# Reordering the second attention and the time mixing of a two-layer decoder on eight cores

## The diff under test

In the attention, TensorE projects the values of the first sequence before it projects queries and keys, as soon as the first sequence's normalised input is there, with one `keep_clock` product in front instead of three. At its end the output product of head 13 goes between the value weighings of heads 14 and 15; the last head's output product takes both sequences' high terms first and its low term when that is there; VectorE makes the low half of output weight 14 two reads later, and ScalarE takes head 13's high half before output weight 15's.

In the time mixing, TensorE puts the keys of a tile into both exponents before it waits for the running maximum; the denominators start with the weighted sum and both denominators and both numerators come ahead of the residuals. VectorE no longer makes the second tile's `den` (`weigh(1)`); GpSimd does. VectorE takes both reciprocals before both divisions. Several `keep_clock` products go.

In the last layer both residuals come right behind the transposes, and the second sequence's base product stands between the two transposes of the routed inputs.

```diff
--- before.py
+++ after.py
@@ -1279,11 +1279,13 @@
 
     def act_last(act):
 
-        for k in range(N - 2, N):
-            exponentials(act, k)
-            o_high(act, k)
-        for k in range(N - 3, N):
-            head_high(act, k)
+        exponentials(act, N - 2)
+        o_high(act, N - 2)
+        exponentials(act, N - 1)
+        head_high(act, N - 3)
+        o_high(act, N - 1)
+        head_high(act, N - 2)
+        head_high(act, N - 1)
 
     def greatest(dve, k):
         dve.wait_ge(scored, k + 1)
@@ -1327,12 +1329,12 @@
         greatest(dve, k + 1)
         invert(dve, k)
         o_multiply(dve, k + 1)
-        o_low(dve, k)
         values_read(dve, k + 1)
         invert(dve, k + 1)
         turned_read(dve, k)
         head_low(dve, k - 1)
         turned_read(dve, k + 1)
+        o_low(dve, k)
         head_low(dve, k)
         o_low(dve, k + 1)
         head_low(dve, k + 1)
@@ -1349,7 +1351,7 @@
                             (lambda: pe.wait_ge(ln["lo_done"], ln["lows"](s + 1))) if k == a == 0 else None)
         last.then_inc(projected, 1)
 
-    def project_values(pe, i):
+    def project_values(pe, i, wait_low=None):
         if not inside(i):
             return
         c, b = divmod(i, B)
@@ -1358,13 +1360,14 @@
             pe.wait_ge(v_done, i)
         halves(nc, v_ps[:, b * V2:(b + 1) * V2],
                [lambda dt: XTh[:, dt, tokens(b)], lambda dt: XTl[:, dt, tokens(b)]],
-               [lambda dt: wv_hi[:, c % 2, dt, :], lambda dt: wv_lo[:, c % 2, dt, :]], DT).then_inc(v_projected, 1)
+               [lambda dt: wv_hi[:, c % 2, dt, :], lambda dt: wv_lo[:, c % 2, dt, :]], DT, wait_low).then_inc(v_projected, 1)
 
     def pe_first(pe):
+        pe.wait_ge(ln["hi_done"], s * B + 1)
+        project_values(pe, 0, lambda: pe.wait_ge(ln["lo_done"], ln["lows"](s) + 1))
         pe.wait_ge(ln["hi_done"], (s + 1) * B)
         project(pe, 0)
         project(pe, 1)
-        project_values(pe, 0)
         pe.wait_ge(bo_done, 2)
         for b in range(B):
             ln["residual"](out_ps[b][:, 0:D], b)
@@ -1404,10 +1407,24 @@
             terms = ((head_hi, o_hi), (head_hi, o_lo), (head_lo, o_hi))
             for at, (hd, o) in enumerate(terms):
                 last = nc.tensor.matmul(out_ps[b][:, 0:D], hd[:, k % RING, tokens(b)], o[:, k % RING, :],
-                                        start=False, stop=(k == N - 1 and at == 2))
-
-            if b == B - 1 or k == N - 1:
+                                        start=False, stop=False)
+
+            if b == B - 1:
                 last.then_inc(multiplied, 1)
+
+    def output_last(pe):
+
+        k = N - 1
+        pe.wait_ge(hi_done, k + 1)
+        pe.wait_ge(olo_done, k + 1)
+        for b in range(B):
+            for o in (o_hi, o_lo):
+                nc.tensor.matmul(out_ps[b][:, 0:D], head_hi[:, k % RING, tokens(b)], o[:, k % RING, :],
+                                 start=False, stop=False)
+        pe.wait_ge(lo_done, k + 1)
+        for b in range(B):
+            nc.tensor.matmul(out_ps[b][:, 0:D], head_lo[:, k % RING, tokens(b)], o_hi[:, k % RING, :],
+                             start=False, stop=True).then_inc(multiplied, 1)
 
     def pe(pe, k):
 
@@ -1433,10 +1450,10 @@
         turn(pe, k)
         turn(pe, k + 1)
         weigh_values(pe, k)
+        output(pe, k - 1)
         weigh_values(pe, k + 1)
-        output(pe, k - 1)
         output(pe, k)
-        output(pe, k + 1)
+        output_last(pe)
 
     return dict(steps=N - 2, heads=N, act_last=act_last, dve_last=dve_last, pe_last=pe_last, sync_bias=sync_bias,
                 sync=sync, sync_out=sync_out, w_multiply=w_multiply, w_high=w_high,
@@ -1599,11 +1616,18 @@
             pool.wait_ge(scanned, 2 * ct + 2)
             tt(num[:, ct, :, :], e_out[:, ct, 0, :, :], aa[:, ct, :, 0:T], ALU.mult).then_inc(num_done[ct], 1)
 
+        def weigh(ct):
+            pool.wait_ge(exped, exped_at("out_sum", ct))
+            pool.wait_ge(scanned, 2 * ct + 1)
+            tt(den[:, ct, :, :], e_out[:, ct, 0, :, :], bb[:, ct, :, 0:T], ALU.mult).then_inc(den_done[ct], 1)
+
         next_weighted(0)
         next_weighted(1)
-        for ct in range(DT):
-            value_out(ct)
-            sum_out(ct)
+        value_out(0)
+        weigh(1)
+        sum_out(0)
+        value_out(1)
+        sum_out(1)
 
     def dve(dve):
         tt = nc.vector.tensor_tensor
@@ -1651,34 +1675,32 @@
         weigh(0)
         scan_bb(1)
         scan_aa(1)
-        weigh(1)
         invert(0)
+        invert(1)
         divide(0)
-        invert(1)
         divide(1)
 
-    def pe_new_exponents(pe, ct):
+    def pe_keys(pe, ct):
+
+        if ct == 0:
+            pe.wait_ge(ln["hi_done"], (s + 1) * B)
+        for ps in (new_ps[ct], out_ps[ct]):
+            nc.tensor.matmul(ps[:, 0:BT].rearrange("p (b t) -> p b t", b=B), ident[:, :], k_of(ct), start=True, stop=False)
+
+    def pe_exponents_of(pe, ct):
 
         if ct == 0:
             pe.wait_ge(minus_done, 1)
         pe.wait_ge(pp_done, ct + 1)
-        out = new_ps[ct][:, 0:BT].rearrange("p (b t) -> p b t", b=B)
-        nc.tensor.matmul(out, ident[:, :], k_of(ct), start=True, stop=False)
-        nc.tensor.matmul(out, minus_ident, pp[:, ct, :, 1:T + 1], start=False, stop=True).then_inc(pe_exponents, 1)
-
-    def pe_out_exponents(pe, ct):
-
-        out = out_ps[ct][:, 0:BT].rearrange("p (b t) -> p b t", b=B)
-        nc.tensor.matmul(out, ident[:, :], k_of(ct), start=True, stop=False)
-        nc.tensor.matmul(out, minus_ident, pp[:, ct, :, 0:T], start=False, stop=True).then_inc(pe_exponents, 1)
-
-    def pe_denominator_first(pe, ct):
-        pe.wait_ge(exped, exped_at("out_value", ct))
-        nc.tensor.matmul(den_ps[ct][:, 0:BT], ident[:, :], flat(e_out[:, ct, 1, :, :]), start=True, stop=False)
+        for ps, t in ((new_ps[ct], 1), (out_ps[ct], 0)):
+            nc.tensor.matmul(ps[:, 0:BT].rearrange("p (b t) -> p b t", b=B), minus_ident, pp[:, ct, :, t:t + T],
+                             start=False, stop=True).then_inc(pe_exponents, 1)
 
     def pe_denominator(pe, ct):
         pe.wait_ge(den_done[ct], 1)
-        nc.tensor.matmul(den_ps[ct][:, 0:BT], ident[:, :], flat(den[:, ct, :, :]), start=False, stop=True)\
+        nc.tensor.matmul(den_ps[ct][:, 0:BT], ident[:, :], flat(den[:, ct, :, :]), start=True, stop=False)
+        pe.wait_ge(exped, exped_at("out_value", ct))
+        nc.tensor.matmul(den_ps[ct][:, 0:BT], ident[:, :], flat(e_out[:, ct, 1, :, :]), start=False, stop=True)\
             .then_inc(den_done[ct], 1)
 
     def pe_numerator(pe, ct):
@@ -1702,8 +1724,8 @@
 
...
@@ -1813,11 +1835,10 @@
         pe.wait_ge(whi_done, 2)
         narrow(0)
         narrow(1)
-        ln["residual"](sum_ps[1][:, 0:D], 1, start=False)
         base(0)
         turn(0)
+        base(1)
         turn(1)
-        base(1)
         delta(0)
         delta(1)
 
@@ -1825,8 +1846,7 @@
 
         for b in range(B):
             ln["pe"](pe, s, b)
-            if b == 0:
-                ln["residual"](sum_ps[b][:, 0:D], b, start=False)
+            ln["residual"](sum_ps[b][:, 0:D], b, start=False)
 
     return dict(sync=sync, act_weights=act_weights, dve_weights=dve_weights, act=act, pe_bias=pe_bias,
                            pe_turn_normalised=pe_turn_normalised,
@@ -2169,7 +2189,7 @@
             keep_clock(8)
             for b in range(B):
                 ln["pe"](pe, LN_MOE0, b)
-            keep_clock(3)
+            keep_clock(1)
             a1["pe_first"](pe)
             for k in range(a1["steps"]):
                 a1["pe"](pe, k)
@@ -2178,24 +2198,20 @@
             for b in range(B):
                 ln["pe"](pe, LN_ATTN1, b)
 
-            keep_clock(6)
+            keep_clock(2)
             for ct in range(DT):
-                k1["pe_new_exponents"](pe, ct)
-                k1["pe_out_exponents"](pe, ct)
-            k1["pe_denominator_first"](pe, 0)
+                k1["pe_keys"](pe, ct)
+                k1["pe_exponents_of"](pe, ct)
             k1["pe_denominator"](pe, 0)
+            k1["pe_denominator"](pe, 1)
             k1["pe_numerator"](pe, 0)
-            k1["pe_denominator_first"](pe, 1)
-            k1["pe_denominator"](pe, 1)
+            k1["pe_numerator"](pe, 1)
             k1["pe_residual"](pe)
             k1["pe_turn"](pe, 0)
-            k1["pe_numerator"](pe, 1)
-            keep_clock(3)
             k1["pe_turn"](pe, 1)
             f1["pe_bias"](pe)
             keep_clock(5)
             f1["pe_turn_normalised"](pe)
-            keep_clock(1)
             f1["pe"](pe)
 
 
```

More of the change, by code:

```diff
@@ L1704, in wkv1 @@
                 pool=pool,
-                dve=dve, pe_residual=pe_residual, pe_new_exponents=pe_new_exponents, pe_out_exponents=pe_out_exponents,
-                pe_denominator_first=pe_denominator_first, pe_denominator=pe_denominator,
+                dve=dve, pe_residual=pe_residual, pe_keys=pe_keys, pe_exponents_of=pe_exponents_of,
+                pe_denominator=pe_denominator,
```

## What the kernel has to compute

```python
x = layernorm(x + L1_attn(x))          # 16 heads of 128, weights = codes * scales
x = layernorm(x + wkv(x, ctx))         # time mixing: a recurrence over 128 tokens, per channel
x = layernorm(x + L1_ffn(x))           # base matmul + one of 8 low-rank experts per token

# L1_attn: q, k, v = x @ (codes * scales) + bias; softmax(q k / sqrt(128)) v, @ wo, + bo
# wkv, per token t:
ww = u + k; q = max(pp, ww)
y = (exp(pp - q) * aa + exp(ww - q) * v) / (exp(pp - q) * bb + exp(ww - q))
# then pp, aa, bb are carried on with decay w
```

## Baseline

| what | value |
|---|---|
| time, median of 3 runs | 208.47 us (208.19 to 208.74) |
| profiled execution: its time | 209.35 us |
| profiled execution: span of its slowest core (core 1) | 207.6 us |
| spans of the 8 cores | 204.2 to 207.6 us |
| busy, share of the span | PE 92%, PEld 82%, DVE 76%, POOL 55%, ACT 53% |
| chain that ended last, by engine | PE 71%, DVE 12%, DMA 6%, issue 4%, POOL 3%, ACT 2% |
| granted TensorE clock, core 1 | 0.988 of full |

### Profiler output for the unedited kernel

One profiled execution on the slowest core, in us unless ns is written; L12 is line 12 of the kernel. 1 busy time (PEld: TensorE's weight loads), 2 busy tenths in 40 slices (PEclk: granted clock), 3 DMA queues, 4 the chain that ended last, 5 costly groups with the idle time before them and its releaser, 6 DMA issues.

```text
span 207.6 us, 4171 instructions; the slowest of 8 cores (204.2 to 207.6 us)
## 1 busy us (share of the span) xinstructions
PE 192.0 (92%) x1374; PEld 170.1 (82%) x1374; DVE 157.0 (76%) x386; ACT 110.7 (53%) x367; POOL 113.9 (55%) x126
## 2 busy tenths in 40 slices
PE   7599999989979999999998999999999998899991
PEld 7566666567869899999988989999899997876890
DVE  0267999794378486968678799799899878679854
ACT  2019698967450654173605878857677764145020
POOL 3159776846741758469513575587567782116202
PEclk9799999999999999999999999999999999999998
DMA  6970699500998942956900738968978100000001
GB/s 129 263 198 8 125 238 300 199 3 0 231 253 240 337 139 54 247 162 185 270 0 3 211 84 205 277 204 257 301 234 275 36 5 2 0 0 3 0 0 51
DMA packets 18423, 29.74 MB, mean 143 GB/s; under 512 B 2753, under 2 KB 7394, under 8 KB 18402
## 3 DMA queue, kind: packets, MB, share of 16 engines
q1 hardware_dynamic: 18402, 29.47, 50.5%
HBM read 29.18 MB, written 0.29 MB: 142 GB/s over the span
## 4 chain that ended last, share of the span: by engine, by line
PE 71%; DVE 12%; DMA 6%; issue 4%; POOL 3%; ACT 2%; SPq 1%; POOLq 0%; DVEq 0%
PE scores L92 18%; PE bank L350 5%; PE scores L493 5%; PE bank L1009 5%; PE bank L1406 4%; PE scores L81 3%; DMA a_w_raw<-in_a_w 3%; DMA p_w<-in_a_w 3%; PE bank L756 3%; PE scores L1908 2%; PE scores L1377 2%; PE bank L1396 2%; PE scores L714 2%; PE scores L485 2%; PE scores L1009 2%
## 5 line engine op out<-in xcount | busy, mean ns | idle before, releaser
L425 ACT ACTIVATE a_probs<-scores,a_negmax 128x128 f32<-128x128 f32 x64 | 22.6, 380 | 4.3 <-DVE a_negmax L432 4.3
L188 POOL TENSOR_TENSOR ln_rstd<-ln_var_eps,minus_half 128x1 f32<-128x1 f32 x12 | 6.6, 552 | 31.4 <-DVE ln_var_eps L136 31.4
L1168 POOL TENSOR_TENSOR a_w_lo<-a_w_full,a_w_hi 128x512 fp32r<-128x512 f32 x16 | 21.2, 1325 | 4.5 <-ACT a_w_hi L1158 4.5
L852 POOL TENSOR_TENSOR m_w_lo<-m_w_raw,m_w_hi 128x1024 fp32r<-128x1024 f32 x8 | 19.0, 2377 | 8.2 <-ACT m_w_hi L844 7.7
L1240 POOL TENSOR_TENSOR a_normed<-a_probs,a_recip 128x256 f32<-128x256 f32 x16 | 11.4, 710 | 19.5 <-DVE a_recip L1301 19.4
L415 POOL TENSOR_TENSOR a_scaled<-a_probs,a_factor 128x1024 f32<-128x1024 f32 x8 | 17.5, 2182 | 6.0 <-DVE a_factor L462 6.0
L1261 ACT ACTIVATE a_probs<-scores,a_negmax 128x128 f32<-128x128 f32 x32 | 11.5, 366 | 16.0 <-DVE a_negmax L1290 16.0
L1143 DVE TENSOR_TENSOR a_w_full<-a_w_raw 128x512 f32<-128x512 f32 x16 | 16.3, 1019 | 1.5 <-DMA a_w_raw<-in_a_w 1.5
L1908 PE MATMUL scores<-ones 128*128 128x128 f32 x100 | 14.7, 298 | 1.1 <-DVE ones L2058 1.1
L1908 PEld LDWEIGHTS scores<-ones 128*128 128x128 f32 x100 | 13.6, 211 | 1.5 <-DVE ones L2058 1.1
L350 PE MATMUL bank<-p_xT,p_w 128*128 128x128 f32 x80 | 12.7, 314 | 2.3 <-DMA p_w<-in_a_w 2.3
(11 more groups left out here) (267 smaller groups left out, 621.7 us busy)
## 6 DMA issues: line engine op xcount, KB each, us to landing
a_w_raw<-in_a_w SPq DMA_DIRECT2D x16, 512.0 KB, 6.2
m_w_raw<-in_m_w SPq DMA_DIRECT2D x8, 512.0 KB, 5.9
a_wv_raw<-in_a_wv SPq DMA_DIRECT2D x8, 512.0 KB, 7.1
a_o_raw<-in_a_wo SPq DMA_DIRECT2D x16, 256.0 KB, 4.5
c_toep<-c_rows_dram SPq DMA_DIRECT2D x1, 2048.0 KB, 13.6
m_w_down<-in_m_down SPq DMA_DIRECT2D x8, 256.0 KB, 5.4
p_w<-in_a_w SPq DMA_DIRECT2D x5, 256.0 KB, 6.1
n_wo<-in_a_wo SPq DMA_DIRECT2D x1, 512.0 KB, 4.3
```

The costliest lines, as they stand in the source:

```text
L425: nc.scalar.activation(probs[:, k % 3, r, :], s_all[k % 2][:, r * T:(r + 1) * T], ACT.Exp, bias=negmax[:, k % 2, r:r + 1], accum_out=sums[ ...
L852: nc.gpsimd.tensor_tensor(w_lo[:, e % RING, :, :], w_raw[:, e % RAW, :, :], w_hi[:, e % RING, :, :].bitcast(F32), ALU.subtract).then_inc(w ...
L1168: nc.gpsimd.tensor_tensor(w_lo[:, h % RING, :, :], w_full[:, h % 2, :, :], w_hi[:, h % RING, :, :].bitcast(F32), ALU.subtract).then_inc(wl ...
```

## Measured

Run time went down by 0.58%.

The changed kernel took 207.91 us (median of 20 runs, 206.82 to 210.24), the kernel before 209.12 us (median of 20). The ratio is 0.9942 with a 95% interval of 0.9916 to 0.9969: 0.58% faster, about 1.2 us (0.65 to 1.75). The profiled execution took 209.56 us, on its slowest core a span of 207.8 us.

A forecast was written before the change was run, and what follows sets the result against it. The prediction took a chain of dependent work between engines as the bound, throughput bounding only the attention's middle. Gains of 0.2 + 0.6 + 0.9 + 0.5 = 2.2 us gave 206.2 us, range 205.3 to 207.4.

The forecast's parts named there:

- Entry: Start of the attention: moving the values' projection (0.71 us) off the chain brings first scores about 0.45 us earlier; 0.2 counted.
- The doubt that a later weight transfer swallows part of an entry gain: Attention, 25 us after its start: the chain passes a weight transfer of 6.87 us, which may absorb part of the 0.45 us.
- Attention's end: End of the attention: output weight 14's low half leaves the chain and head 13's output fills a wait; worth 0.6 us.
- The mechanism of the low half: End of the attention: output weight 14's low half, 0.62 us on the chain, goes behind last reciprocal, normalisation, turn and weighing.
- the output of head 13 moves into the wait for the last head's halves: End of the attention: TensorE does head 13's output product while waiting for the last head's halves; part of the 0.6 us.
- Time mixing: Time mixing stage: second weighing on GpSimd, divisions behind both reciprocals, keys taken early; together worth 0.9 us.
- VectorE's second weighing of 0.79 us: Time mixing: it stands directly ahead of two reciprocals that set the stage's end; on GpSimd, the first can start at once.
- The keys taken early: Time mixing: putting the keys into the exponents ahead of the wait for the running maximum gives 0.1 us.
- at no cost: Time mixing: VectorE's divisions can move behind both reciprocals without losing time.
- Last layer: Last layer: residual (0.64 us busy) leaves the narrow-to-base stretch, second base product fills the routing wait, 0.1 lost; worth 0.5 us.
- The way to the other side: Last 15 us: TensorE's clock falls, products estimated at 3 us take twice as long, giving 209.3 us; slower had chance 0.05.

## Afterwards

### Why the prediction was right and wrong

The direction was right and the size was not: 2.2 us of gain were forecast, the ratio gives 1.2 us (0.65 to 1.75) and the stages 1.41 us. The measured 207.91 us lies above the forecast's 205.3 to 207.4 us for two reasons. About 0.8 us is the forecast's own error, step by step below. About 0.65 us is the starting point: the kernel before took 208.47 us in the three runs that the forecast started from, and 209.12 us in the twenty that stand beside the changed kernel's. Either alone would have left the time inside the range (207.0 and 206.9 us); together they give 207.6, and the last 0.3 us lie within the interval of the measurement.

The main cause of the gain is the shortening of the three dependent stages behind the weight transfers: the attention's end by 0.41 us, the time mixing by 0.70 us, the last layer by 0.49 us, on every core alike. Of the 0.8 us that the stages fall short of the forecast, 0.39 belong to the attention's entry (counted as if all of it reached the end), 0.19 to its end and 0.20 to the time mixing. At the entry and in the time mixing one engine was credited with the end while another engine's queue set it; at the attention's end a wait was to be filled that came to 0.07 us in the kernel before.

- *Entry, forecast 0.2 us gained; the step failed in sign.* The forecast followed TensorE: values out of the way, first scores earlier by 0.45 us. They came 0.53 us earlier, but the second head's, counted from the normalisation's second statistics, came after 11.55 us instead of 11.36. The forecast did not see who held VectorE: the values first push the projections back, so ScalarE makes the high half of head 3's weights 0.18 us later, GpSimd the low half 0.18 us later, and VectorE's product for head 4 (two operands in SBUF) ends 0.54 to 0.55 us after GpSimd in either kernel. With the change it took 1.61 us; with ScalarE's high half alone moved forward GpSimd was done before it, it took 0.68 us, and the second head came after 10.65 us. With TensorE's old order alone put back the loss was gone (11.36 us again). The doubt that a later weight transfer swallows part of an entry gain had no gain to act on.
- *Attention's end, forecast 0.6 us; measured 0.41 (from the last head's greatest scores to the next statistics, 6.21 to 5.80 us).* The mechanism of the low half was right: the low half of output weight 14, taken from ahead of the last reciprocal, brought that forward by 0.52 us of the forecast's 0.62; the reciprocal then waits 0.15 us for ScalarE's exponentials. The step that failed is "the output of head 13 moves into the wait for the last head's halves". There was next to no such wait: from the last turn to the statistics TensorE was busy for 3.42 of 3.49 us before the change, and for all of the 3.59 us after it. Delaying the last weighing by one output product and the first sequence's output by the second's cost 0.09 us, as TensorE's old order put back alone showed (5.71 against 5.80 us).
- *Time mixing, forecast 0.9 us; measured 0.70 (from the attention's statistics to the time mixing's, 15.22 to 14.52 us), by other means.* The failed step is that VectorE's second weighing of 0.79 us, ahead of the two reciprocals, sets the end. With it alone back on VectorE the first reciprocal started 0.77 us later, but the stage grew by 0.17 us only: TensorE's denominators, numerators, residuals and turns follow the same weighing, which ends nearly as early on either engine, and reach the turns 0.07 us apart. The keys taken early, sized at 0.1 us, brought 0.25 us where the clock held. The remaining 0.28 us, by subtraction and if the parts add, belong to the rest (denominators and numerators first, both reciprocals before both divisions, fewer clock products) and were not run by themselves. That the divisions move behind both reciprocals "at no cost" was not run by itself either. What the traces show is that both tiles' turns now queue behind TensorE's residuals: the stage ends 0.90 us after the last division's end (190.09 to 190.99) instead of 0.58 us (194.25 to 194.83), and the residuals moved ahead of the second denominator gave 0.16 us of that back.
- *Last layer, forecast 0.5 us; measured 0.49 (to its first statistics, 7.80 to 7.31 us).* The residual is off the stretch between narrow and base products, the second base product fills the wait for the routing, and the narrow products start 0.09 us later, as forecast. This rests on the two traces; no run took it apart.
- *The way to the other side, a fall of TensorE's clock in the time mixing.* It did not happen in the profiled execution of the change (14.52 us on all cores). It was near: with the keys behind the wait again, four of eight cores fell to half clock and lost 1.5 to 1.7 us, where the forecast had put 3 us on such a fall.

### What to carry to other kernels

Before crediting an engine with the end of a stage, move its queue forward by the hoped-for gain on paper and look which other queue then ends within that distance: 0.79 us taken from VectorE gave 0.17 us, because TensorE's queue, which hung on the same weighing, ended close behind. When work is moved earlier, follow the work that it pushes back through every engine, since an operation off the chain can hold another engine (GpSimd's low half held VectorE's product). Before filling a wait, find it in the trace: the one at the attention's end came to 0.07 us. Clock products may go where real work takes their place, and the place of that work must then be kept.

### What the runs showed of the hardware

- A VectorE product of two SBUF operands and a GpSimd subtraction that began first do not share: VectorE's 128x512 product took 0.68 us with GpSimd idle, and 1.61 us when GpSimd's 1.28 us began 0.21 us ahead of it, ending 0.54 us after GpSimd. The Trainium skill, "SBUF — State Buffer", section "SBUF: two separate sides", says that the two engines contend for one pair of ports as an exclusive lock, held for the whole instruction by whoever starts first, for VectorE operations with two SBUF inputs; the trace agrees where GpSimd starts first, with 0.54 us left after its end of the 0.68 us. The reciprocal, which reads PSUM, kept its 1.76 us with three GpSimd operations beside it (1.74 and 1.75 us before).
- TensorE's clock fell on four of eight cores of one execution, by the same program, behind two standstills of 0.92 us: pairs of products of 0.59 us then took 1.06 us, at a granted clock of 0.50 instead of 1.00 (1.2 instead of 2.4 GHz). A core that kept 1.00 had the same standstills. The Trainium skill, "TensorE: Matmul & The Clock Gate", section "What's actually happening", says that the throttled state is the default and activity releases it; the windows agree as far as 0.50 came behind the standstills and 1.00 came back under work. Why these four cores and not the others stays open.
